# A shared key tile for two query segments, and one key kept apart, in an attention and feed-forward kernel

**Profile.** How to read it: one execution, slowest core, us unless ns; L and a number is a source line. 1 busy time by engine, 2 the same in 40 slices (tenths; PEclk the granted TensorE clock), 3 DMA queues, 4 the chain that set the end, 5 groups by cost and what they waited for, 6 DMA issues and landing times.

```text
span 1175.3 us, 20655 instructions
## 1 busy us (share of the span) xinstructions
PE 1098.6 (93%) x8548; PEld 507.3 (43%) x8548; DVE 976.0 (83%) x1336; ACT 622.0 (53%) x719; POOL 34.1 (3%) x41
## 2 busy tenths in 40 slices
PE   5899999999999999999999999999999998999049
PEld 3443344434443444344434443444333332787049
DVE  7667978797879788988989888987888899849996
ACT  3455555555555555555555555555555555449652
POOL 0400000000000000000000000000000000003200
PEclk9999999999999999999999999999999999999579
DMA  5000300010001000100010001000000000000002
GB/s 168 1 1 2 117 1 19 1 37 2 20 1 37 1 19 2 37 1 20 1 37 1 20 1 38 1 20 1 20 10 11 10 11 10 1 1 1 0 1 73
DMA packets 27324, 22.24 MB, mean 19 GB/s; under 512 B 8477, under 2 KB 23006, under 8 KB 27230
## 3 DMA queue, kind: packets, MB, share of 16 engines
q1 hardware_dynamic: 27230, 20.92, 5.8%
HBM read 18.55 MB, written 2.22 MB: 18 GB/s over the span
## 4 chain that ended last, share of the span: by engine, by line
PE 81%; DVE 7%; ACT 4%; issue 4%; POOL 0%; POOLq 0%; DVEq 0%; ACTq 0%
PE ps L1145 29%; PE ps L1129 28%; PE ps L1028 5%; PE ps L1081 4%; PE ps L1038 3%; PE ps L1047 3%; PE ps L1247 3%; PE ps L1292 3%; DVE acc L785 2%; PE ps L1058 1%; DVE gt L955 1%; ACT z L609 1%; ACT z L611 1%; DVE e_buf L829 1%; DVE fst L672 1%
## 5 line engine op out<-in xcount | busy, mean ns | idle before, releaser
L531 ACT ACTIVATE e_buf<-ps 128x1024 f32<-128x1024 f32 x416 | 426.5, 1025 | 319.4 <-PE ps L1129 319.4
L1145 PE MATMUL ps<-e_buf,vb 64*64 64x512 f32 x3328 | 436.1, 594 | 4.4 <-DVE e_buf L829 4.2
L785 DVE TENSOR_TENSOR acc<-acc,e_buf 128x1024 f32<-128x1024 f32 (+1 forms) x352 | 428.1, 1216 | 0.0
L829 DVE TENSOR_SCALAR e_buf<-e_buf 128x1024 f32<-128x1024 f32 x416 | 284.0, 683 | 96.5 <-ACT e_buf L531 96.4
L1145 PEld LDWEIGHTS ps<-e_buf,vb 64*64 64x64 f32 x3328 | 120.3, 133 | 243.6 <-issue 212.6
L1129 PE MATMUL ps<-qb,kb_odd 64*64 64x512 f32 x1664 | 216.0, 589 | 0.0
L1129 PE MATMUL ps<-qb,kb_even 64*64 64x512 f32 x1664 | 215.9, 589 | 0.0
L1129 PEld LDWEIGHTS ps<-qb,kb_odd 64*64 64x64 f32 x1664 | 63.8, 133 | 114.7 <-issue 114.4
L1129 PEld LDWEIGHTS ps<-qb,kb_even 64*64 64x64 f32 x1664 | 63.7, 133 | 114.3 <-issue 114.2
L821 DVE TENSOR_TENSOR xacc<-ps,xacc 128x512 f32<-128x512 f32 x60 | 41.4, 692 | 56.3 <-PE ps L1081 56.3
L1247 PE MATMUL ps<-hT,wgu 128*128 128x512 f32 x288 | 67.7, 396 | 0.1
(11 more groups left out here) (126 smaller groups left out, 636.1 us busy)
## 6 DMA issues: line engine op xcount, KB each, us to landing
rden<-inv_rows SPq DMA_DIRECT2D x62, 128.0 KB, 2.8
xacc<-in_x_dram SPq DMA_DIRECT2D x4, 512.0 KB, 7.0
wst<-in_L_xattn_Wkv_dram SPq DMA_DIRECT2D x16, 128.0 KB, 2.7
out_dram<-z SPq DMA_DIRECT2D x7, 256.0 KB, 2.2
wst<-in_L_xattn_Wq_dram SPq DMA_DIRECT2D x8, 128.0 KB, 2.7
wo_raw<-in_L_xattn_Wo_dram SPq DMA_DIRECT2D x8, 128.0 KB, 3.5
acc<-in_ctx_dram SPq DMA_DIRECT2D x2, 512.0 KB, 7.1
den_spread<-den_row SPq DMA_DIRECT2D x62, 2.0 KB, 1.7
```

Of the source, the lines that this page charges most:

```text
L531: nc.scalar.activation(e_buf[:, g % E_BUFS, :, :], sc[:, g % 2, :, :], ACT.Exp, scale=float(DH) ** -0.5).then_inc(exp_done, 1)
L785: dve.tensor_tensor(acc[0:r, t0 % 3, :, :], a, e_buf[0:r, (ST * t0 + st) % E_BUFS, :, :], ALU.add).then_inc(summed, 1)
L829: dve.tensor_scalar(tile, tile, EXP_LO, EXP_HI, ALU.max, ALU.min).then_inc(clip_done, 1)
L1145: ins = pe.matmul(ps_o[DH * h:DH * h + DH, half, :], vb[rows, p % 2, st, DH * h:DH * h + DH], e_buf[rows, g % E_BUFS, h, :], start=(st == ...
```

**Starting point.**

| what | value |
|---|---|
| median of 3 runs | 1176.95 us (1175.2 to 1177.44) |
| the profiled execution, its own time | 1177.15 us |
| span in its trace | 1175.3 us |
| TensorE matmul busy | 1098.6 us (93%) |
| VectorE busy | 976.0 us (83%) |
| ScalarE busy | 622.0 us (53%) |
| chain that ended last | TensorE 81%, VectorE 7%, ScalarE 4%, issue 4% |
| scores (line 1129) in that chain | 28% |
| values (line 1145) in that chain | 29% |

**Computes.**

```python
# x: 2048 x 256, context: 1601 x 256, 16 heads of 64, feed-forward width 768, all float32
q  = (layernorm(layernorm(x)) * w_l + b_l) @ Wq          # 2048 queries
k, v = split((layernorm(context) * w_c + b_c) @ Wkv)    # 1601 keys
attn = softmax(clip(q @ k.T / 8, -11, 11))              # per head
x  = x + tanh(g_xattn) * ((attn @ v) @ Wo + bo)
x  = x + tanh(g_ffn) * ffn(layernorm(x))                # quantised gate/up/down projections
```

**Change tried.** Keys 1536 to 1599 of two successive segments (an even one and the next) share one key tile: rows 0 to 63 hold those of the even segment, rows 64 to 127 those of the odd one. An even segment has 13 steps, an odd one 12, so there are 400 tiles and not 416. Each half of the shared tile is added to its own segment's sum by an instruction of its own; the odd segment's share of o goes to a bank of the job ring, is copied by ScalarE and joined by VectorE (one more VectorE addition for each odd segment). Key 1600 is computed apart: its weights are folded with Wq at the start, the exponentials of all heads and queries stored in DRAM, and each segment adds `exp * v` to o (one VectorE instruction) and `exp` to its denominator. The scaling of o moves from step 11 to step 1 or 2 of the segment three behind, and y is projected four segments behind; in the last segments both stay near their old place. The statistics of the first layernorm of x are taken at steps 0 and 1 of segment 0, before at steps 1 to 3.

```diff
 ST = -(-S // P)
 SLAST = S - (ST - 1) * P
+FULL = S // P
+HALF = P // 2
+KEYS = FULL * P + HALF
+CTXW = KEYS + HALF + 1
 SB = -(-S // NB)
 LN3 = ST + NT
 SEGS = PAIRS * NBS
@@ -55,7 +59,35 @@
...
+    return min(NB, KEYS - b * NB)
+
+
+def steps_of(t):
+
+    return FULL + (t + 1) % 2
+
+
+def tiles_to(t, st=0):
+
+    return (2 * FULL + 1) * (t // 2) + (FULL + 1) * (t % 2) + st
+
+
+def sums_to(t, n=0):
+
+    return FULL * t + n
+
...
 
 def y_segments(t):
 
-    if t <= WT0:
-        return [t - 3] if t >= 3 else []
-    return [t - 3, t - 2] if t == WT0 + 1 else [t - 2]
+    early = [t - 4] if 4 <= t <= WT0 + 2 else []
+    return early + ([t - 2] if t > WT0 else [])
+
+
+def scaled_in(t):
+
+    if t == WT0:
...
 def segment_jobs(t):
@@ -123,8 +161,8 @@
                 (4, ("k", 0, 3)), (4, ("v", 0, 3)), (4, ("lT", 1, 0)), (4, ("lT", 1, 1)),
                 (6, ("q", 1)), (6, ("lT", 2, 0)), (6, ("lT", 2, 1)), (6, ("k", 1, 0)),
                 (8, ("v", 1, 0)), (8, ("lT", 3, 0)), (8, ("lT", 3, 1))]
-        return jobs
-    jobs = []
+        return jobs + [(8, ("kvl",)), (FULL, ("m", 1))]
+    jobs = [(0, ("el",))] if t == 2 else []
     for p, b in kv_blocks(t):
         jobs += [(0, ("k", p, b)), (0, ("v", p, b))]
     if t + 1 < SEGS:
@@ -135,6 +173,8 @@
         jobs += [(0, ("den", DENS[turn_in(t)][0]))]
     if WT0 <= t < WT0 + 3:
         jobs += [(0, ("wT", t - WT0, j)) for j in range(3)]
+    if t % 2 == 0:
+        jobs += [(FULL, ("m", t + 1))]
     return jobs
...
             for b in range(1, NBS):
                 load_x(b)
             load_pair(1, 1)
+            sp.wait_ge(in_x[NBS - 1], 16)
+            for k in range(KT):
+                sp.dma_start(wkv_all[k], Wkv[P * k:P * k + P, :]).then_inc(in_wkv, 16)
+            sp.dma_start(wq_all[:, :, :], Wq.rearrange("(k p) n -> p k n", k=KT)).then_inc(in_wq, 16)
+
+            def turn_last_key_weights():
+
+                await_taken(sp, ("kvl",))
+                for n in range(4):
+                    sp.dma_start(kvl_rows[n:n + 1, :], el_one[QB * n:QB * n + 1, :]).then_inc(kvl_stored, 16)
+                sp.wait_ge(kvl_stored, 64)
+                sp.dma_start(ebc[:, :, :].rearrange("p a n -> p (a n)"),
+                             kvl_rows[0:2, :].rearrange("(o a) n -> o (a n)", o=1).to_broadcast([P, 2 * NB])).then_inc(klb_landed, 16)
+                sp.dma_start(vl[:, :], kvl_rows[2:4, :].rearrange("a (q p) -> p (a q)", p=P),
+                             allow_slow_non_contiguous=True).then_inc(vl_landed, 16)
+
+            def store_last_key():
+
+                sp.wait_ge(el_clip, 1)
+                for b in range(NBS):
+                    sp.dma_start(el_rows[b, :, :], el_one[QB * b:QB * b + H, :]).then_inc(el_stored, 16)
+                sp.wait_ge(el_stored, 16 * NBS)
+                p, b = ORDER[SEGS - 1]
+                for h in range(2):
+                    sp.dma_start(el_cols[:, h, :], el_rows[b, 2 * p + h, :].rearrange("(q p) -> p q", p=P),
+                                 allow_slow_non_contiguous=True).then_inc(el_cols_landed, 16)
+
+            def load_last_key(t, j):
+
+                p, b = ORDER[t]
+                sp.wait_ge(wl_mult, KT)
+                for h in range(2):
+                    sp.dma_start(ebc[DH * h:DH * h + DH, j, :],
+                                 el_rows[b, 2 * p + h:2 * p + h + 1, :].to_broadcast([DH, NB])).then_inc(ebc_landed, 16)
 
             def load_ffn_weights():
...
@@ -362,9 +452,17 @@
             def turn_denominator(i):
 
                 segs = DENS[i]
-                await_taken(sp, ("den", segs[0]))
                 if i:
                     sp.wait_ge(inv_done, i)
+                    sp.wait_ge(o_fixed, segs[0])
+                for j, t in enumerate(segs):
+                    p, b = ORDER[t]
+                    load_last_key(t, j)
+                    sp.dma_start(el_spread[2 * QB * j:2 * QB * j + 2 * QB, :],
+                                 el_rows[b, 2 * p:2 * p + 2, :].rearrange("c (p e) -> (c p) e", p=QB)).then_inc(el_spread_landed, 16)
+                if segs[-1] == SEGS - 2:
+                    load_last_key(SEGS - 1, 1)
+                await_taken(sp, ("den", segs[0]))
                 rows = 2 * len(segs)
                 for c in range(rows):
                     sp.dma_start(den_spread[QB * c:QB * c + QB, :],
@@ -378,6 +476,10 @@
...
@@ -512,28 +612,49 @@
 
             def half_out(seg, t):
 
-                act.wait_ge(pv_done, Seg(t).count(ST, ST))
-                if t >= 3:
-                    await_job(act, ("y", t - 3, 1), seg)
-                nc.scalar.copy(oT[:, t % 3, :], ps_o[:, 0, :]).then_inc(o_half, 1)
+                act.wait_ge(pv_done, tiles_to(t + 1))
+                if t >= 5:
+                    await_job(act, ("y", t - 5, 1), seg)
+                nc.scalar.copy(oT[:, t % 5, :], ps_o[:, 0, :]).then_inc(o_half, 1)
+
+            def shared_out(t):
+
+                key = ("m", t)
+                await_job(act, key)
+                if t >= 5:
+                    await_job(act, ("y", t - 5, 1))
+                nc.scalar.copy(oT[:, t % 5, :], ps_m[:, bank_of(key), :]).then_inc(job_taken[bank_of(key)], 1)
...
-                        back = Seg(t0 if st >= E_BUFS else t0 - 1)
-                        s0 = max((st - E_BUFS) % ST, 1)
-                        act.wait_ge(summed, back.count(ST - 1, s0))
+                        act.wait_ge(pv_done, g + 1 - E_BUFS)
+                        act.wait_ge(summed, sums_after(*tile_at(g - E_BUFS)))
                     nc.scalar.activation(e_buf[:, g % E_BUFS, :, :], sc[:, g % 2, :, :], ACT.Exp,
                                          scale=float(DH) ** -0.5).then_inc(exp_done, 1)
-                    if st == 1 and t0 >= 1:
+                    if st == 1 and t0 % 2 == 1:
+                        shared_out(t0)
                         half_out(seg, t0 - 1)
...
             def add_e(seg, st):
 
-                t0, r = seg.t0, rows_of(st)
+                t0 = seg.t0
+                n = 1 if st == 1 else st + t0 % 2
+                a = acc[:, t0 % 3, :, :]
                 if st == 1:
-                    a = e_buf[:, (ST * t0) % E_BUFS, :, :]
+                    a = e_buf[:, tiles_to(t0) % E_BUFS, :, :]
                 else:
-                    a = acc[0:r, t0 % 3, :, :]
-                    dve.wait_ge(summed, seg.count(ST - 1, st - 1))
-                dve.wait_ge(clip_done, seg.count(ST, st + 1))
-                dve.tensor_tensor(acc[0:r, t0 % 3, :, :], a, e_buf[0:r, (ST * t0 + st) % E_BUFS, :, :],
-                                  ALU.add).then_inc(summed, 1)
+                    dve.wait_ge(summed, sums_to(t0, n - 1))
+                dve.wait_ge(clip_done, tiles_to(t0, st + 1))
+                dve.tensor_tensor(acc[:, t0 % 3, :, :], a, e_buf[:, tiles_to(t0, st) % E_BUFS, :, :], ALU.add).then_inc(summed, 1)
+
+            def add_shared(t):
+
+                even = t - t % 2
+                rows = slice(HALF * (t % 2), HALF * (t % 2) + HALF)
+                dve.wait_ge(summed, sums_to(t, 1 if t % 2 else FULL - 1))
+                dve.wait_ge(clip_done, tiles_to(even, FULL + 1))
+                a = acc[rows, t % 3, :, :]
+                dve.tensor_tensor(a, a, e_buf[rows, tiles_to(even, FULL) % E_BUFS, :, :], ALU.add).then_inc(summed, 1)
...
+            def w_last_key(k):
+
+                dve.wait_ge(klb_landed, 16)
+                dve.wait_ge(in_wq, 16)
+                dve.tensor_tensor(wq_all[:, k, :], wq_all[:, k, :], ebc[:, :, :].rearrange("p a n -> p (a n)"), ALU.mult).then_inc(wl_mult, 1)
+
+            def w_last_key_sum(k):
+
+                dve.wait_ge(wl_mult, k + 1)
+                dve.tensor_reduce(wl[:, k, 0:H], wq_all[:, k, :].rearrange("p (h d) -> p h d", d=DH), AX_X, ALU.add).then_inc(wl_done, 1)
+
+            def clip_last_key():
+
+                await_taken(dve, ("el",))
+                dve.tensor_scalar(el_one[:, :], el_one[:, :], EXP_LO, EXP_HI, ALU.max, ALU.min).then_inc(el_clip, 1)
...
 
                 dve.wait_ge(den_landed, 16 * rows_turned(i + 1))
+                dve.wait_ge(el_spread_landed, 8 * rows_turned(i + 1))
                 rows = 2 * QB * len(DENS[i])
+                dve.tensor_tensor(den_spread[0:rows, :], den_spread[0:rows, :], el_spread[0:rows, :], ALU.add).then_inc(den_whole, 1)
+                dve.wait_ge(den_whole, i + 1)
                 dve.reciprocal(inv_spread[0:rows, :], den_spread[0:rows, :]).then_inc(inv_done, 1)
+
+            def add_last_key(t, j):
+
+                p = ORDER[t][0]
+                dve.wait_ge(vl_landed, 16)
+                dve.wait_ge(ebc_landed, 32 * (t + 1))
+                dve.wait_ge(o_out, t + 1) if t < SEGS - 1 else await_taken(dve, ("m", t))
+                dve.scalar_tensor_tensor(out=oT[:, t % 5, :], in0=ebc[:, j, :], scalar=vl[:, p:p + 1], in1=oT[:, t % 5, :],
+                                         op0=ALU.mult, op1=ALU.add).then_inc(o_fixed, 1)
 
```

(208 more changed lines are left out.)

68 lines of the change are left out of this document (44 added, 24 removed).

**Forecast.** TensorE was taken to bound the attention at 1.71 us a tile, VectorE only the last two segments. Sum: 1177 - 27.4 + 4.3 + 5 + 3 = 1161.9 us, taken as 1161.5 us, range 1156 to 1168 us.

**After the run.**

| what | before | after |
|---|---|---|
| median | 1177.06 us (4 runs, 1175.2 to 1177.44) | 1159.1 us (4 runs, 1158.11 to 1159.89) |
| the profiled execution, its own time | 1177.15 us | 1158.46 us |
| span in its trace | 1175.3 us | 1156.7 us |
| TensorE matmul busy | 1098.6 us | 1075.9 us |
| VectorE busy | 976.0 us | 1006.6 us |

The account below looks back on a forecast made before the run.

Parts of the forecast that it names:

- Sixteen tiles at 1.71 us, 27.4 us: Attention: 16 of 416 key tiles removed, all TensorE time on the path, 16 x 1.71 = 27.4 us saved.
- Two TensorE jobs for key 1600, 4.3 us: TensorE: two added jobs for key 1600, each of eight 32-column matmuls, cost about 4.3 us.
- Most of VectorE's new work is hidden in the clusters, where it waits anyway: Clusters: nearly all added VectorE work (32.6 us less 11 us for clips) lands where VectorE waits, 0.96 and 1.81 us.
- The six clusters that quantise weights give 5 us back: Six weight-quantising segments: 1.85 us before y's first addition, less 0.96 us idle, 0.9 us each; with later denominators 5 us cost.
- The scaling taken out of step 11 gains next to nothing: Steady steps: VectorE needs 1.74 us a tile, so moving the scaling from step 11 gains next to nothing.
- The VectorE-paced tail costs 3 us: Last two segments, VectorE-paced at 1.88 us a tile: added instructions at step 10 and the last join cost about 3 us.
- The start gives back what turning the weights costs, nothing in all: Start: turning key 1600's weights may hold VectorE 1 to 2 us; earlier statistics of x give about as much back.

**Why the prediction held, and which of its steps missed.**

The main cause is the 16 tiles. TensorE starts a tile of keys every 1.72 us, and outside the start and the last segments nothing else bounds the attention; with 16 of 416 tiles left out of the old kernel and nothing else changed, it took 1150.17 us for 1177.89 us, 27.7 us less. The change gives 9 to 10 us of that back and is 18 us faster. The forecast was 1161.5 us (1156 to 1168), measured 1159.1 us. The cluster below is the other work that TensorE does at the start of each segment (k, v, q, the output projection y and the denominator sums). Intervals run from ScalarE's copy of q in one segment to that in the next. Point by point:

- *Sixteen tiles at 1.71 us, 27.4 us.* Held: 27.7 us when measured alone. The shared tile takes 1.72 us like every other.
- *Two TensorE jobs for key 1600, 4.3 us.* A little too much: 3.7 us. In the changed kernel's timeline the one runs from 62.94 us to the next batch at 64.79 us, the other from 99.72 to 101.57 us, 1.85 us each.
- *Most of VectorE's new work is hidden in the clusters, where it waits anyway.* Held. The instruction that adds key 1600 to o costs nothing in a cluster without weights: cut to one column it left those intervals unchanged within 0.02 us. The place is what hides it: with this instruction and the scaling of o moved to steps 10 and 11 of the even segments, where VectorE has no idle time, the kernel took 1175.9 us.
- *The six clusters that quantise weights give 5 us back.* Too much: 3.6 us. Each interval is 0.60 us longer than its like without weights in the changed kernel (29.29 us for 28.69 us, 31.30 us for 30.70 us), where 0.9 us was worked out. Over the whole span the weight loads of the denominator sums wait 11.4 us for the addition of y, before 7.4 us. The instruction for key 1600 makes 0.52 us of each: cut to one column, 28.77 us were left for 29.29 us, against 28.67 us before.
- *The scaling taken out of step 11 gains next to nothing.* It probably gains a little: the interval from segment 4 to 5 and its like, six in all, fell from 30.95 us to 30.70 us (in three of them the 0.60 us of the weights come on top). That makes 1.5 us. With only the tiles left out, and the scaling still at step 11, it stayed at 30.95 us. No run moved the scaling alone.
- *The VectorE-paced tail costs 3 us.* This term was mis-sized most: it costs about 6.7 us. From the q of segment 26 to the end three tiles fall away (+5.2 us) and one y that was put off is made up (-1.8 us), so the gain should have grown from 21.9 to 25.3 us; it fell to 18.6 us. With the instruction that adds key 1600 cut to one of 512 columns (the kernel took 1150.77 us) 4.0 us of that came back. By the intervals, 1.0 us of it lies in the cluster of segment 27, where two of these instructions stand in front of the additions of y (29.32 us for 28.31 us), and 0.56 and 0.52 us lie in the two intervals that follow. The two instructions at step 10 of the last segment cost about 1.1 us: TensorE waits 2.05 us and not 0.98 us. Behind that wait it ran at a granted clock of 0.57 (978 to 982 us), and the values took 1.98 us for 1.09 us. VectorE sets the pace there, so only about 0.5 us of the lost clock counts: from the addition behind the wait to the last additions into x (line 1075) it took 7.50 us and not 6.95 us, as VectorE waited 0.59 us for TensorE. The other 2.7 us are not separated by a run. The largest part that the timelines show is the addition of the half tile, which segment 31 still makes. An addition of 64 rows takes as long as one of 128 (1215 ns on average, both), so sharing a tile saves VectorE a clip and no addition. TensorE's wait in that stretch is 1.64 us where it was 0.70 us. Another part is the join, which VectorE now does in two instructions behind each other (981.16 and 981.87 us) where ScalarE copied one half before. The changed kernel, and below it the kernel before:

```profile
956.98 1.22 DVE L915 TENSOR_TENSOR acc<-acc,e_buf 64x1024 f32<-64x1024 f32 x1
...
963.70 1.09 PE L1361 MATMUL ps<-e_buf,vb 64*64 64x512 f32 x8 [1.64 <-DVE e_buf L1000]
```

```profile
983.24 1.09 PE L1145 MATMUL ps<-e_buf,vb 64*64 64x512 f32 x8 [0.70 <-DVE e_buf L829]
```

- *The start gives back what turning the weights costs, nothing in all.* Wrong, and luckily on the other side. Turning the weights cost no wait (segment 1 to 2: 28.03 us for 27.90 us, with the second job and one tile less in it), and the new order of segment 0, with the statistics of x taken earlier, gained 4.6 us there. With the order of segment 0 put back alone the kernel took 1165.4 us, and the interval from the first copy of q to the next, 31.14 us in the changed kernel and 35.75 us before, was 35.79 us again.

The two terms that were too small, tail (3.7 us too little cost) and start (4.6 us of gain left out), nearly cancel, and the forecast time was close partly by that luck. The spans add up so: 1175.3 - 27.5 (16 x 1.72) - 4.6 + 0.8 (the first q came later, 21.56 us for 20.72 us) + 3.7 + 3.6 - 1.5 + 6.7 = 1156.5 us, measured 1156.7 us. The old kernel's start shows why the order counts. First its timeline, then its stretches (us of the stretch; busy us and count of TensorE, weight loads, VectorE, ScalarE and GpSimd; granted clock; DMA share; GB/s):

```profile
41.71 10.87 POOL L416 TENSOR_SCALAR z<-xacc,lnt 128x256 f32<-128x256 f32 x12 [29.42 <-DVE lnt L747]
...
48.32 1.97 PE L1017 MATMUL ps<-ident,z 128*128 128x128 f32 x8 [3.17 <-POOL z L416]
```

```profile
47.00:52.00 5.00, 3.68 (x20) 2.26 (x24) 0.29 (x1) 1.55 (x2) 5.00 (x9) 0.66 0.02 3
```

And the changed kernel:

```profile
35.13 13.86 POOL L518 TENSOR_SCALAR z<-xacc,lnt 128x256 f32<-128x256 f32 x12 [23.10 <-DVE lnt L867]
...
46.09 1.07 PE L1210 MATMUL ps<-ident,z 128*128 128x128 f32 x8 [0.25 <-ACT kb_even L567]
```

```profile
47.00:52.00 5.00, 5.00 (x37) 1.80 (x36) 2.93 (x4) 3.25 (x4) 3.17 (x4) 1.00 0.01 3
```

With the statistics done at steps 0 and 1, GpSimd starts to normalise x at 35.13 us and not 41.71 us. TensorE's 3.17 us wait for it is gone, and with it the stretch at a mean clock of 0.66.

**What to carry to other kernels.**

Where one engine starts its batches without a gap, a batch less is worth its pitch (27.7 us for 16 of 1.72 us), and the second engine's extra work is free only in steps in which that engine already waits: find them by its idle time in each step, and not by its share of the span. Price an added instruction again for every stage, since the same 0.6 us was free in most clusters, cost 0.5 us where the idle time was used up, and 0.5 to 0.6 us at most of its places in the tail. Look at the first microseconds as carefully as at the loop; a side edit there was worth a quarter of the net gain.

**What the runs showed of the hardware.**

Behind a wait TensorE can lose clock as well. In the old kernel a wait of 3.17 us that ended at 48.32 us was followed by matmuls at a mean granted clock of 0.66, and eight transposes took 1.97 us; without the wait they took 1.07 us, at full clock. The two levels are 2.4 GHz and 1.2 GHz. The gain of 4.6 us there is more than the wait of 3.17 us, about half as much again. It happened once more at the end of the attention, in the changed kernel:

```profile
974.00:978.00 4.00, 1.58 (x16) 0.21 (x8) 4.00 (x8) 2.63 (x5) 0.00 (x0) 1.00 0.00 0
978.00:982.00 4.00, 3.58 (x13) 1.74 (x14) 3.97 (x6) 0.00 (x0) 0.00 (x0) 0.57 0.00 0
```

TensorE had waited before (0.79 and 2.05 us in front of the values), and the next 4 us ran at 0.57. In the kernel with the one-column instruction, where the waits were 0.80 and 0.98 us, the clock stayed full at this place, as it did in the old kernel behind waits of 0.72 and 1.25 us (granted clock 1.00 from 995 to 1003 us):

```profile
971.50:975.50 4.00, 2.69 (x15) 1.65 (x16) 4.00 (x6) 0.72 (x2) 0.00 (x0) 1.00 0.00 0
```

The Trainium skill, page "TensorE: Matmul & The Clock Gate", section "HAM oscillation — how this bites in real kernels", tells of the same order of things: matmuls, a wait, and matmuls at half clock behind it. The traces agree, with 1.97 us for 1.07 us after the wait of 3.17 us.

VectorE's instructions overlap a little: the clip has 0.69 us and the addition 1.22 us, 1.91 us together, but in steps without idle time a tile takes 1.74 us (501.01 to 502.75 us before). So an added instruction of 0.68 us holds VectorE for 0.60 us: in the changed kernel a join starts at 502.19 us and the next clip at 502.79 us. The Trainium skill, page "Perfetto Trace Analysis", section "Optimizing Scalar/DVE Operations", says that a part of the latency in the profile, the write's acknowledgement, overlaps with the next instruction. The 0.08 us between 0.68 and 0.60 us agrees with it.
